# Two transformer layers on one core: the first unit's norm and transposes moved ahead of the weight folds

## The chip, the cores and the metric

The kernel runs on one core of one Trainium2 chip. The metric is device time in microseconds of a whole execution. The five engines are TensorE (PE), VectorE (DVE), ScalarE (ACT), GpSimd (POOL) and SyncE (SP, which issues most of the DMAs). They run their own instruction streams and meet at semaphores.

## The reference

`x` has 16 sequences of 512 tokens with 128 channels. Four sublayers follow one another, each as `x = x + layernorm(f(layernorm(x)))`. What the change touches is the way into the first one:

```python
x = L0_attn_x                                   # (16, 512, 128)
x = x + _layernorm(_L0_attn_ref(_layernorm(x, axis=-1), ...), axis=-1)

# in _L0_attn_ref: 16 heads of 8 channels
q = (x @ Wq + bq).reshape(B, T, H, D)
kv_latent = jax.nn.gelu(x @ Wkd + bkd, approximate=False)
lat = kv_latent[..., :L] + kv_latent[..., L:]
kv = lat @ Wku + bku                            # k and v
attn = softmax(causal(q k^T / sqrt(D)))
out = (attn @ v) @ Wo + bo
```

Then come a mixture of experts with a mixing matrix `mix_w`, a gain and a router (layer 0), a second attention with linear position biases, and a second mixture of experts (layer 1).

## The kernel before

A unit is one sequence: 512 tokens, held as four tiles of 128 tokens by 128 channels (`TT` is 4). `sweep` calls `body(n, turn)` on each engine for n from -2 to 18 in layer 0. One call works on several units at once: it prepares unit n + 2 (norm, transposes, projections), finds the maxima of the scores of unit n + 1, does the attention of unit n, and finishes and routes units n - 1 to n - 3. Each `body` has 16 slots, and the place of each piece of work in an engine's stream is given by `if slot == ...` lines; so the order is written out by hand. Unit 0 is prepared in the call with n = -2, unit 1 in a call with n = -1, whose other half (the maxima of unit 0) comes after it.

The way of a unit through its preparation, with the lines of before: VectorE takes statistics of x (L543, L548) and stores the negated mean (L586); GpSimd adds the epsilon (L672) and raises to the power -0.5 with a tile full of -0.5 (L677); VectorE normalises (L553); TensorE transposes four tiles through an identity matrix (L262); ScalarE copies them out of PSUM (L448); TensorE multiplies by `wkd` (L269), ScalarE applies the gelu (L451); TensorE makes q (L275), then k (L282), then v (L293), and ScalarE copies each out (L424, L441). One PSUM bank, `misc`, serves all of these in turn. GpSimd and VectorE split q and k into three bf16 parts (L684, L690, L598, L695); SyncE writes the parts to `stack_dram` (L777, six DMAs for a unit) and loads them back as `q_stack` and `k_stack` (L820, L821, four DMAs of 512 KB). The maxima (L229, L234 on TensorE, L509 on VectorE) need that load.

Ahead of the first `body` stands a prologue on each engine:

- SyncE issues the load of units 0 and 1 of x (L1963, semaphore `x_first`), every second of the 33 constants (L1965), the load of the other 14 units (L1966), waits for all constants (`all_loaded`), writes constant rows to `stack_dram` (L840, L841, six DMAs), and waits for `token_set`.
- ScalarE issues the other constants (L2002).
- VectorE zeroes the two halves of `k_stack` that no load writes (`zero_keys`), waits for all constants, writes some tables of token numbers (`route_rows_vector`), then does the vector part of the weight folds (`fold_vector`: biases and gains are taken into `bo`, `be1`, `mix` and the router, and the row means of five weights are taken out), and waits for `folded`.
- TensorE waits for all constants, does three small products for the folds (`fold_tensor`), and waits for `folded`.
- GpSimd zeroes `v_aug` and sets its ones (`set_values`), waits for all constants and for `folded`.

The folded weights are used by the output projection (`wo`), by the mixing product and by the router, which unit 0 reaches in calls with n = 1 and later. No product of a unit's preparation reads one.

```python
        @block.tensor
        def _(pe):
            pe.wait_ge(*all_loaded)
            fold_tensor(pe, nc, W)
            pe.wait_ge(W.folded, 1)
```

```python
            if slot in (6, 8) and ahead and has(n + 2):
                which = 0 if slot == 6 else 1
                dve.wait_ge(A.rest_ready, 2 * (now + 2) + which + 1)
                v.tensor_copy(A.part[:, which, 1, :], A.rest[:, :]).then_inc(A.mid_ready, 1)
```

## Time and profile before

| | us |
|---|---|
| three runs | 2535.46, 2536.85 and 2537.53; median 2536.85 |
| the profiled execution, its own time | 2535.24 |
| its span | 2533.4 |
| TensorE matmuls busy | 2073.4 (82% of the span) |
| VectorE busy | 1733.2 (68%) |
| ScalarE busy | 1458.5 (58%) |
| GpSimd busy | 1066.7 (42%) |

The span runs from the first instruction to the last that the profile shows; the execution's own time is 1.8 us longer. Busy shares are averages over the whole span. They say nothing of the first 60 us, in which the engines mostly wait for one another. That stretch is read from the timeline: each row has the start, the time taken, the engine and line, the operation, what it writes and reads, and in brackets how long the engine had been idle and what ended that. An engine's name with a q (SPq, ACTq) is its instruction queue issuing a DMA. "PEld" are TensorE's weight loads.

### The profile page before, as it was taken

What the parts mean: (1) busy time and instruction counts of PE and PEld (TensorE: products, weight loads), DVE (VectorE), ACT (ScalarE), POOL (GpSimd) and SP (SyncE); (2) the same over time, 40 slices, a digit from 0 to 9 for tenths busy, and PEclk for the clock granted to TensorE, in tenths of its full rate; (3) what the DMA queues carried; (4) which work ended last, traced back from release to release, by engine and by line L of the source; (5) the groups of instructions that cost most, each with busy time, mean ns of one, the idle gap of its engine ahead of it and who ended that gap; (6) DMA issues with size and microseconds to landing.
All of it is one profiled execution on the core that took longest, in us unless ns stands there. A gap on an engine that the chain in (4) does not pass through costs nothing. (4 is left out here: it accounts for less than half of the span.)

```text
span 2533.4 us, 62753 instructions
## 1 busy us (share of the span) xinstructions
PE 2073.4 (82%) x17604; PEld 1333.0 (53%) x17788; DVE 1733.2 (68%) x5209; ACT 1458.5 (58%) x3386; POOL 1066.7 (42%) x1223
## 2 busy tenths in 40 slices
PE   4899999898999964999947889988889899379940
PEld 1455555554555543999933555554545554267730
DVE  4877777676777732555537788888888886345567
ACT  1467666565666650777722566665666666256644
POOL 3112434433434444677751113333333332556655
PEclk9999999999999985999968999999999999689975
DMA  7332233332223215222233343334333440433345
GB/s 194 76 77 65 73 94 96 90 88 75 74 74 90 67 62 115 63 69 68 67 100 94 98 101 100 101 106 118 103 91 98 109 105 22 112 90 91 89 137 173
DMA packets 215149, 235.25 MB, mean 93 GB/s; under 512 B 30652, under 2 KB 194812, under 8 KB 206556
## 3 DMA queue, kind: packets, MB, share of 16 engines
q1 hardware_dynamic: 193980, 195.59, 29.4%
q0 software_dynamic: 17088, 35.29, 4.6%
q8 instruction: 132, 2.16, 0.4%
q10 hardware_dynamic: 3824, 1.17, 0.2%
q14 instruction: 125, 1.02, 0.1%
HBM read 129.29 MB, written 105.03 MB: 92 GB/s over the span
## 5 line engine op out<-in xcount | busy, mean ns | idle before, releaser
L509 DVE TENSOR_REDUCE neg_max<-m_ps 128x1 f32<-128x384 f32 (+3 forms) x1408 | 862.8, 638 | 251.3 <-PE m_ps L234 178.5
L393 ACT ACTIVATE probs<-s_ps 128x1024 f32<-128x1024 f32 (+3 forms) x1024 | 693.8, 703 | 426.2 <-PE s_ps L196 397.1
L234 PE MATMUL m_ps<-k_stack,q_stack 128*128 128x128 bf16 (+3 forms) x1984 | 488.7, 302 | 0.0
L196 PE MATMUL s_ps<-q_stack,k_stack 128*128 128x384 bf16 (+3 forms) x1928 | 471.8, 296 | 0.0
L194 PE MATMUL s_ps<-ident_sb,causal_sb 128*128 128x128 bf16 x2048 | 410.0, 221 | 41.4 <-ACT probs L393 21.0
L229 PE MATMUL m_ps<-causal_sb,ident_sb 128*128 128x128 bf16 (+2 forms) x1408 | 352.0, 250 | 96.9 <-DVE neg_max L509 80.1
L212 PE MATMUL o_ps<-probs,v_aug 128*32 128x512 f32 (+3 forms) x4096 | 382.9, 446 | 1.0 <-issue 0.4
L1254 POOL DMA_INDIRECT sorted_in<-route_rows,route_row x256 | 256.5, 1002 | 248.0 <-DVE route_row L1099 154.0
L1522 POOL DMA_INDIRECT token_out<-x_out,x_ids x278 | 297.8, 1071 | 148.4 <-issue 86.0
L1456 ACT ACTIVATE x_hidden<-s_ps,x_tile 128x128 f32<-128x128 f32 x828 | 243.6, 366 | 117.9 <-PE s_ps L1423 80.5
L229 PEld LDWEIGHTS m_ps<-causal_sb,ident_sb 128*128 128x128 bf16 x1408 | 137.6, 98 | 241.9 <-DVE neg_max L509 214.1
L194 PEld LDWEIGHTS s_ps<-ident_sb,causal_sb 128*128 128x128 bf16 x2048 | 197.3, 99 | 121.9 <-ACT probs L393 57.9
L1423 PE MATMUL s_ps<-x_rows_t,x_tile 128*128 128x128 f32 x1656 | 246.4, 285 | 8.2 <-DVE x_rows_t L1483 5.4
L196 PEld LDWEIGHTS s_ps<-q_stack,k_stack 128*128 128x128 bf16 x2048 | 201.2, 98 | 94.5 <-issue 12.0
L1433 PE MATMUL m_ps<-x_tile,x_hidden 128*128 128x128 f32 x1656 | 230.8, 275 | 0.2 <-DVE x_out L1498 0.2
L234 PEld LDWEIGHTS m_ps<-k_stack,q_stack 128*128 128x128 bf16 x2048 | 193.2, 100 | 69.7 <-issue 5.7
L1423 PEld LDWEIGHTS s_ps<-x_rows_t,x_tile 128*128 128x128 f32 x1656 | 209.5, 194 | 26.1 <-DVE x_tile L1488 6.9
L1433 PEld LDWEIGHTS m_ps<-x_tile,x_hidden 128*128 128x128 f32 x1656 | 208.0, 193 | 0.4 <-issue 0.4
L695 POOL TENSOR_TENSOR part<-rest,part 128x512 bf16<-128x512 f32 x64 | 74.5, 1164 | 233.9 <-DVE part L598 233.9
L1496 DVE SCALAR_TENSOR_TENSOR x_ids<-x_rows,x_tile 128x1 uint32<-128x1 f32 x278 | 75.8, 273 | 126.2 <-PE m_ps L1433 122.0
L1465 ACT ACTIVATE x_tile<-x_weights 128x643 f32 (+1 forms) x139 | 104.0, 748 | 68.2 <-issue 34.7
L212 PEld LDWEIGHTS o_ps<-probs,v_aug 128*32 128x32 f32 x4096 | 81.2, 108 | 111.2 <-issue 59.5
(211 smaller groups left out, 2810.8 us busy)
## 6 DMA issues: line engine op xcount, KB each, us to landing
q_stack<-stack_dram SPq DMA_DIRECT2D x64, 512.0 KB
k_stack<-stack_dram SPq DMA_DIRECT2D x64, 512.0 KB
stack_dram<-part SPq DMA_DIRECT2D x64, 384.0 KB
x_rows<-sorted_in SPq DMA_DIRECT2D x278, 65.0 KB
stack_dram<-part SPq DMA_DIRECT2D x64, 256.0 KB
stack_dram<-part SPq DMA_DIRECT2D x64, 128.0 KB
route_shared<-token_out SPq DMA_DIRECT2D x16, 512.0 KB, 4.2
last_got_sb<-token_out SPq DMA_DIRECT2D x16, 512.0 KB, 4.1
```

The lines of the kernel that those rows point to most:

```text
L194: mm(bank[:, 0:P], W.causal[:, :], W.ident16[:, :], start=True, stop=False, skip_group_check=True)
L196: last = mm(bank[:, 0:T - kt * P], A.k_stack[:, cur, half, pair, kt * P:(kt + 1) * P], A.q_stack[:, cur, pair, kt * P:T], start=False, sto ...
L212: last = mm(W.o_ps[32 * c:32 * c + 32, kt * P:T], A.v_aug[:, buf, kt, 4 * j + c, :], A.probs[:, g % 4, half, 0:T - kt * P], start=(kt == 0 ...
L229: mm(bank[:, :, keys - P:keys], W.ident16[:, :], W.causal[:, :].unsqueeze(1).to_broadcast([P, heads, P]), start=True, stop=False, skip_gro ...
L234: last = mm(bank[:, h - h0, :], A.q_stack[:, nxt, pair, qt * P:(qt + 1) * P], A.k_stack[:, nxt, half, pair, 0:keys], start=False, stop=(h ...
L393: do(A.probs[:, g % 4, :, 0:T - kt * P], W.s_ps[:, 2 * (g % 2):2 * (g % 2) + 2, 0:T - kt * P], ACT.Exp, scale=SCALE).then_inc(A.probs_read ...
L509: v.tensor_reduce(A.neg_max[:, ph, qt, h0:h0 + heads], W.m_ps[:, g % 2, 0:heads * (qt + 1) * P].rearrange("p (h k) -> p h k", h=heads), AX ...
L1254: pool.indirect_dma_start(W.sorted_in, bass.IndirectOffsetOnAxis(ap=R.row[:, turn, t, j:j + 1], axis=0), R.rows[:, turn, t, :], None).then ...
L1423: last = mm(W.s_ps[:, i, f * P:(f + 1) * P], X.tile[:, (k + 1) % 8, f * P:(f + 1) * P], X.rows_t[:, i, :], start=True, stop=True)
L1433: last = mm(W.m_ps[:, i, 0:C], X.hidden[:, (k - 1) % 4, f * P:(f + 1) * P], X.tile[:, (k - 1) % 8, F + f * C:F + (f + 1) * C], start=(f == ...
L1456: last = nc.scalar.activation(X.hidden[:, (k + 1) % 4, f * P:(f + 1) * P], W.s_ps[:, i, f * P:(f + 1) * P], func, bias=X.tile[:, (k + 1) % ...
L1522: pool.indirect_dma_start(W.token_out, bass.IndirectOffsetOnAxis(ap=X.ids[:, b:b + 1], axis=0), X.out[:, b, :], None).then_inc(X.out_writt ...
```

## The change

TensorE: `fold_tensor` moves from the prologue to slot 2 of the first call (n = -2), behind the transposes of unit 0; the wait for `folded` moves to the beginning of the call with n = 0. VectorE: the first half of `zero_keys` stays ahead; the second half, the token tables and `fold_vector` with its wait move to slot 2 of the first call, behind the norm of unit 0. GpSimd: sets the tile of -0.5 with a memset of its own, so that this constant is not loaded, and no longer waits for constants or folds. ScalarE: runs one gelu on 64 numbers into a tile that nobody reads (`warm`), behind its wait for the constants. The rest is bookkeeping of semaphores (`v_zeroed` is merged into `v_set`, `rows_set` counts to 2). With one constant fewer, the constants behind it in the list change between SyncE's and ScalarE's queue.

```diff
@@ attention_tensor
+        if layer == 0 and isinstance(n, int) and n == 0:
+            pe.wait_ge(W.folded, 1)
         for slot in range(SLOTS):
...
             if slot == 2 and ahead and has(n + 2):
                 free = project_x()
+            if slot == 2 and layer == 0 and isinstance(n, int) and n == -2:
+                fold_tensor(pe, nc, W)
...
             if slot == 11 and isinstance(n, int) and n == -2:
-                pe.wait_ge(A.v_set, layer + 1)
+                pe.wait_ge(A.v_set, 2 * layer + 3)
@@ attention_vector
                 normalise(A.xn, x_in)
+            if slot == 2 and layer == 0 and isinstance(n, int) and n == -2:
+                zero_keys(nc, A, 1)
+                dve.wait_ge(*W.all_loaded)
+                route_rows_vector(dve, nc, W)
+                fold_vector(dve, nc, W)
+                dve.wait_ge(W.folded, 1)
@@
-def zero_keys(dve, nc, A):
-    nc.vector.memset(A.k_stack[64:P, :, 0, :, :].bitcast(F32), 0.0)
-    nc.vector.memset(A.k_stack[0:64, :, 1, :, :].bitcast(F32), 0.0).then_inc(A.rows_set, 1)
+def zero_keys(nc, A, half):
+    rows = slice(64 - 64 * half, P - 64 * half)
+    nc.vector.memset(A.k_stack[rows, :, half, :, :].bitcast(F32), 0.0).then_inc(A.rows_set, 1)
@@ attention_sync
-                sp.wait_ge(A.rows_set, 1)
+                sp.wait_ge(A.rows_set, 2)
@@ sandwich
-        (W.upto, W.partition, W.numbers, W.regions, W.minus_half) = (constant(name, consts[name]) for name in
-            "upto partition numbers regions minus_half".split())
+        (W.upto, W.partition, W.numbers, W.regions) = (constant(name, consts[name]) for name in
+            "upto partition numbers regions".split())
+        W.minus_half, W.warm = sb(ctx, "minus_half", [P, 8]), sb(ctx, "warm", [64, 1])
@@ tensor
             pe.wait_ge(*all_loaded)
-            fold_tensor(pe, nc, W)
-            pe.wait_ge(W.folded, 1)
@@ scalar
             act.wait_ge(*all_loaded)
+            nc.scalar.activation(W.warm[:, :], W.bkd[:, :], ACT.Gelu)
@@ vector
-            zero_keys(dve, nc, A)
-            dve.wait_ge(*all_loaded)
-            route_rows_vector(dve, nc, W)
-            fold_vector(dve, nc, W)
-            dve.wait_ge(W.folded, 1)
+            zero_keys(nc, A, 0)
@@ gpsimd
+            nc.gpsimd.memset(W.minus_half[:, :], -0.5).then_inc(A.v_set, 1)
             set_values(pool, nc, A, 0)
-            pool.wait_ge(*all_loaded)
-            pool.wait_ge(W.folded, 1)
+            pool.wait_ge(A.v_set, 3)
```

How this moves the instructions at the start of the program. TensorE before (the names are those of the tiles; `xn` is the normalised x, `s_ps` and `misc` are PSUM banks):

```order
L1783 MATMUL s_ps<-wo_sb,columns_sb 128x128 [waits constants_loaded]
L1784 MATMUL s_ps<-mix_sb,columns_sb 128x128
L1785 MATMUL s_ps<-router_sb,columns_sb 128x8
L262 MATMUL misc<-ident_sb,xn 128x128 [waits xn_ready,folded]
L262 MATMUL misc<-ident_sb,xn 128x128 x3
L269 MATMUL misc<-xn_t,wkd_sb 64x512 [waits xnt_ready]
L275 MATMUL misc<-xn_t,wq_sb 128x512 [waits xnt_ready,gelu_ready]
```

and now:

```order
L262 MATMUL misc<-ident_sb,xn 128x128 [waits xn_ready,constants_loaded]
L262 MATMUL misc<-ident_sb,xn 128x128 x3
L1793 MATMUL s_ps<-wo_sb,columns_sb 128x128
L1794 MATMUL s_ps<-mix_sb,columns_sb 128x128
L1795 MATMUL s_ps<-router_sb,columns_sb 128x8
L269 MATMUL misc<-xn_t,wkd_sb 64x512 [waits xnt_ready]
L275 MATMUL misc<-xn_t,wq_sb 128x512 [waits xnt_ready,gelu_ready]
```

The three fold products stand behind the transposes, and the transposes wait for the constants and the norm, no longer for the folds.

VectorE before, from the end of the fold to the first cast of the parts:

```order
L1812 TENSOR_SCALAR wo_sb<-wo_sb,row_means_sb 128x128 x2
L639 MEMSET route_seen 128x7 [waits folded]
L543 BN_STATS stats<-x_sb 128x6 [waits x_first]
L543 BN_STATS stats<-x_sb 128x6 x3
L548 BN_AGGR mean_var<-stats 128x2 [waits xn_stats]
L548 BN_AGGR mean_var<-stats 128x2 x3
L586 TENSOR_SCALAR minus_mean<-mean_var 128x4 [waits xn_var]
L553 TENSOR_SCALAR xn<-x_sb,minus_mean,rstd 128x128 [waits mean_kept,xn_rstd]
L553 TENSOR_SCALAR xn<-x_sb,minus_mean,rstd 128x128 x3
L598 CAST part<-rest 128x512 [waits rest_ready] x2
```

VectorE now, from its first memset to the first cast of the parts (L608 is L598 of before; the fold's rows between its first and its last are left out in the second piece):

```order
L657 MEMSET k_stack 64x3x2048
L649 MEMSET route_seen 128x7
L547 BN_STATS stats<-x_sb 128x6 [waits x_first]
L547 BN_STATS stats<-x_sb 128x6 x3
L552 BN_AGGR mean_var<-stats 128x2 [waits xn_stats]
L552 BN_AGGR mean_var<-stats 128x2 x3
L590 TENSOR_SCALAR minus_mean<-mean_var 128x4 [waits xn_var]
L557 TENSOR_SCALAR xn<-x_sb,minus_mean,rstd 128x128 [waits mean_kept,xn_rstd]
L557 TENSOR_SCALAR xn<-x_sb,minus_mean,rstd 128x128 x3
L657 MEMSET k_stack 64x3x2048
L1861 TENSOR_SCALAR token_first_sb<-partition_sb 128x1 [waits constants_loaded]
```

```order
L1822 TENSOR_SCALAR bo_sb<-bo_sb,row_means_sb 128x128 [waits fold_step]
L1822 TENSOR_SCALAR be_sb<-be_sb,row_means_sb 128x128
L1822 TENSOR_SCALAR mix_sb<-mix_sb,row_means_sb 128x128
L1822 TENSOR_SCALAR wo_sb<-wo_sb,row_means_sb 128x128 x2
L608 CAST part<-rest 128x512 [waits rest_ready,folded]
L608 CAST part<-rest 128x512 [waits rest_ready]
```

Before, both memsets, the token tables and the whole fold stood ahead of the first BN_STATS; now they stand between the norm and the cast.

## Rows read from the trace of the kernel before

**Rows 1.** The page, busy time of each engine and its share of the span.

```profile
PE 2073.4 (82%) x17604; PEld 1333.0 (53%) x17788; DVE 1733.2 (68%) x5209; ACT 1458.5 (58%) x3386; POOL 1066.7 (42%) x1223
```

**Rows 2.** Timeline, 0 to 14 us, GpSimd and VectorE; start us, us, engine, line, operation.

```profile
0.75 5.22 POOL L653 MEMSET v_aug<- 128x6144 f32 x1 [0.29 <-POOLq L2122]
...
2.10 5.18 DVE L646 MEMSET k_stack<- 64x6144 f32 x1 [1.97 <-issue]
...
8.60 5.18 DVE L647 MEMSET k_stack<- 64x6144 f32 x1 [1.32 <-issue]
```

**Rows 3.** Timeline, 4 to 26 us, SyncE's DMA issues.

```profile
4.20 0.43 SPq L1965 DMA_DIRECT2D minus_half_sb<-in_minus_half  x1
...
9.71 0.43 SPq L1965 DMA_DIRECT2D columns_sb<-in_be  x1
...
14.17 8.34 SPq L840 DMA_DIRECT2D stack_dram<-in_q_rows  x1
...
25.08 0.59 SPq L841 DMA_DIRECT2D stack_dram<-in_k_rows  x1
```

**Rows 4.** Timeline, 14 to 20 us, TensorE and VectorE: the folds.

```profile
14.18 0.28 DVE L1851 TENSOR_SCALAR token_first_sb<-partition_sb 128x1 f32<-128x1 f32 x3 [0.40 <-DMA columns_sb<-in_be]
...
14.20 0.79 PE L1783 MATMUL s_ps<-wo_sb,columns_sb 128*128 128x128 f32 x2 [14.20 <-DMA columns_sb<-in_be]
...
15.21 0.43 PE L1785 MATMUL s_ps<-router_sb,columns_sb 128*128 128x8 f32 x2
...
15.76 0.29 DVE L1795 TENSOR_TENSOR bo_sb<-bo_sb,s_ps 128x128 f32<-128x128 f32 x1 [0.70 <-PE s_ps L1785]
...
19.10 0.47 DVE L1812 TENSOR_SCALAR wo_sb<-wo_sb,row_means_sb 128x128 f32<-128x128 f32 x2
```

**Rows 5.** Timeline, 19 to 26 us: the first unit's norm and transposes.

```profile
19.62 0.28 DVE L543 BATCH_NORM_STATS2 stats<-x_sb 128x6 f32<-128x128 f32 x1
...
21.39 0.21 POOL L672 TENSOR_SCALAR rstd<-mean_var 128x4 f32<-128x4 f32 x1 [14.93 <-DVE mean_var L548]
...
22.76 1.11 DVE L553 TENSOR_SCALAR xn<-x_sb,minus_mean,rstd 128x128 f32<-128x128 f32 x4 [1.55 <-POOL rstd L677]
...
24.02 1.09 PE L262 MATMUL misc<-ident_sb,xn 128*128 128x128 f32 x4 [8.37 <-DVE xn L553]
```

**Rows 6.** Timeline, 25 to 33 us, ScalarE and TensorE.

```profile
25.19 1.28 ACT L448 ACT_TABLE_LOAD   x1 [25.06 <-PE misc L262]
...
26.49 0.60 ACT L448 ACTIVATE xn_t<-misc 128x512 f32<-128x512 f32 x1
...
27.10 1.28 ACT L451 ACT_TABLE_LOAD   x1
...
27.23 1.94 PE L269 MATMUL misc<-xn_t,wkd_sb 128*64 128x512 f32 x2 [2.12 <-ACT xn_t L448]
...
29.94 2.07 PE L275 MATMUL misc<-xn_t,wq_sb 128*128 128x512 f32 x2 [0.77 <-ACT gelu L451]
```

**Rows 7.** Timeline, 33 to 58 us: the first unit's parts, its load, first maxima.

```profile
34.68 0.43 DVE L598 CAST part<-rest 128x512 bf16<-128x512 f32 x1 [10.81 <-POOL rest L690]
...
36.42 5.04 SPq L777 DMA_DIRECT2D stack_dram<-part  x6
...
44.48 0.49 SPq L820 DMA_DIRECT2D q_stack<-stack_dram  x1
...
57.07 0.61 PE L229 MATMUL m_ps<-causal_sb,ident_sb 128*128 128x512 bf16 x1 [1.99 <-DMA k_stack<-stack_dram]
```

**Rows 8.** Windows; us, each engine's busy us, granted clock, DMA share, GB/s.

```profile
29.00:30.00 1.00, 0.23 (x2) 0.06 (x1) 0.00 (x0) 0.68 (x1) 0.00 (x0) 1.00 0.00 0
...
1330.00:1393.00 63.00, 50.22 (x325) 21.60 (x331) 50.12 (x108) 18.75 (x34) 7.10 (x9) 0.82 0.35 95
```

**Rows 9.** Groups by line and form, 190 to 700 us: total us, mean ns of one.

```profile
L269 PE MATMUL misc<-xn_t,wkd_sb 128*64 128x512 f32 x20 | 10.7, 618 | 0.0
...
L275 PE MATMUL misc<-xn_t,wq_sb 128*128 128x512 f32 x20 | 10.2, 592 | 0.0
```

More of the change, by code:

```diff
@@ L111, in __init__ @@
             "y_full y_ready y_stats y_var y_rstd y_normed".split())
-        (self.x_ready, self.xn_eps, self.y_eps, self.v_zeroed, self.v_set, self.rows_set, self.rows_written) = (sem(name) for name in
-            "x_ready xn_eps y_eps v_zeroed v_set rows_set rows_written".split())
+        (self.x_ready, self.xn_eps, self.y_eps, self.v_set, self.rows_set, self.rows_written) = (sem(name) for name in
+            "x_ready xn_eps y_eps v_set rows_set rows_written".split())
 def max_schedule():
@@ L640, in attention_vector @@
     sweep(dve, body, -2 if layer == 0 else -3)
[L643 to L647 removed]
+def zero_keys(nc, A, half):
+    rows = slice(64 - 64 * half, P - 64 * half)
+    nc.vector.memset(A.k_stack[rows, :, half, :, :].bitcast(F32), 0.0).then_inc(A.rows_set, 1)
 def set_values(pool, nc, A, layer):
[L653 to L654 removed]
+    nc.gpsimd.memset(A.v_aug[:, :, :, :, :], 0.0).then_inc(A.v_set, 1)
+    pool.wait_ge(A.v_set, 2 * layer + 2)
     nc.gpsimd.memset(A.v_aug[:, :, :, :, D:D + 1], 1.0).then_inc(A.v_set, 1)
```

4 lines of the change are left out of this document (1 added, 3 removed).

## Prediction

> **What bounds the kernel now.** I read the page first, then the timeline of the first 60 us, then windows of DMA and clock, and groups by form. On the page TensorE is busy for 82% of the span [rows 1]. That is the steady state, and this change leaves it alone. What it touches lies before the first maxima of unit 0, at 57.07 us [rows 7], and there the reader should see one serial chain in which most engines wait. VectorE zeroes half of k_stack, sits 1.3 us, zeroes the other half until 13.78 [rows 2]. The constants land at 14.18. TensorE makes the fold products from 14.20 to 15.64, and VectorE ends the fold at 19.57 [rows 4]. Only then comes the norm of unit 0: statistics from 19.62, GpSimd's rstd from 21.39, xn from 22.76 to 23.87, transposes from 24.02 to 25.11 [rows 5]. ScalarE then needs a table before it can copy: 1.28 us of load and 0.60 us of copy, and wkd's product starts at 27.23 [rows 6]. From there product, copy, split, write and load follow each other up to the first maxima. x for unit 0 was asked for first of all, and GpSimd was done with v_aug soon after 5.97 [rows 2]: nothing but the order of the streams holds the norm behind the fold.
>
> **The change, part by part.**
>
> *The norm goes ahead.* VectorE's first memset ends at 7.28. If the same pause of 1.3 us follows as before [rows 2], statistics start at 8.6. From first statistic to last xn took 23.87 - 19.62 = 4.25 us, GpSimd's part in it included [rows 5], so xn is ready at 12.9, or at 11.6 without the pause. That is before the constants (14.18), among them the identity matrix. So the transposes no longer wait for VectorE: they wait for the constants.
>
> *Constants.* One load fewer stands in SyncE's queue. It took 0.43 us to issue [rows 3], and the last constant, issued at 9.71, is one of those behind it. If its landing moves as much as its issue, the constants are there at about 13.75; if other loads decide, at 14.18 as before. The constants behind it also change queues, so a small loss is as possible. I take 13.9, and keep 13.6 and 14.4 as ends.
>
> *TensorE.* Transposes from 13.9, 1.09 us [rows 5], then the three fold products, 15.64 - 14.20 = 1.44 us [rows 4]; with two handoffs of a few hundredths wkd's product starts at 16.5, in place of 27.23 [rows 6]. The copy is not later than that: ScalarE's load of the gelu table stands ahead of its wait for constants, the small gelu is done soon after them, and the Copy follows the last transpose at 15.0 with its 0.60 us. So both table loads of before [rows 6] leave this chain. The first had cost 1.28 us on it; the second stood beside wkd's product and cost nothing. The fold products cost some 0.8 us, since the copy would be ready at 15.7: a small price paid on TensorE to clear VectorE.
>
> *The sum.* 27.23 - 16.5 = 10.7 us.
>
> *What moved behind.* VectorE must be back for the first cast of q's parts, which started at 34.68 [rows 7] and is now due at 24.0. After xn at 12.9 comes the second memset, 5.18 us [rows 2], to 18.1; the token tables ran from 14.18 to 15.06 (the fold's first row at 15.76 had been waited for 0.70 us) [rows 4], so 0.9 us, to 19.0; the fold from its first row at 15.76 to 19.57 [rows 4], 3.8 us, to 22.8. Its TensorE products (done at 16.5) and the constants are there long before. So the fold ends 1.2 us ahead of the cast and costs nothing. That cover is thin: with one more pause of 1.3 us it is gone, and with pauses of 2.0 and 1.3 us the cast is about 2.1 us late, and with it everything behind. Behind the cast on VectorE stand k's cast and unit 1's statistics; GpSimd, then SyncE wait for the cast.
>
> *SyncE.* `token_set` comes at 19.0 in place of about 15. SyncE was stuck in issuing the first constant row from 14.17 to 22.51, behind the load of x, and had its six rows out at 25.67 [rows 3], so this wait ends before it is asked for. The first parts of q were written from 36.42 [rows 7], now from 25.7, just as SyncE comes free. The rows' data were through before 29, when the DMA share was 0 [rows 8]; q's parts now share that time. But the load waits for k's parts too, and the last of the six issues ended only at 36.42 + 5.04 = 41.46, now 30.8, with all else through. It costs nothing; at worst, if that traffic is pushed on past 29, I put it at 1 us. The load of k_stack (L821) needs `rows_set` 2, given at 18.1 and asked for at 33.8.
>
> *GpSimd.* The memset of 128 by 8 values costs some 0.1 us ahead of v_aug; GpSimd then waits for statistics anyway.
>
> *Two engines at once.* In rows 2 the memset of k_stack takes 5.18 us beside GpSimd's memset and 5.18 without it: no sign of a clash. The Trainium skill ("SBUF — State Buffer", who interferes with whom) says that a VectorE instruction with two SBUF inputs, and one that reads SBUF in a two-port mode, shuts GpSimd out while it lasts. By that rule the end of the fold, which now lies near GpSimd's cast and subtraction of q at 22 to 24 us, would cost up to two of its instructions of 0.3 us, 0.6 us in all, where the rows alone give nothing.
>
> Removed waits are 10.7 us in sum. The first load then starts at 44.48 - 10.7 = 33.8 and the first maxima at 46.4. From there on no engine waits for anything that is tied to the start of the program: x for units 2 to 15 was asked for at 10 us and all DMA was quiet by 29 [rows 8]. So the whole kernel is shifted. Against the profiled execution's own time: 2535.24 - 10.7 = 2524.5. That execution was 1.6 us below the median of the three runs, so against the median 2536.85 - 10.7 = **2526.2 us**, 0.42% faster. From no change a measurement of this kernel can tell about 0.2%, 5 us.
>
> **Rivals.**
>
> *The fold comes late.* The pauses "issue" of 1.97 and 1.32 us [rows 2] are not explained by the trace, and VectorE's early stream now has more and shorter instructions. For it: they are there in an early stretch. Against: in the later fold, from 14 to 20 us, there was none. It gives 10.7 - 2.1 = 8.6 us, with a clash of 0.6 us 8.0 us: 2528.9.
>
> *TensorE's clock rises earlier.* In the first 57 us wkd's product took 1.94 and q's 2.07 us [rows 6]; later two such instructions take 2 x 618 = 1.24 and 2 x 592 = 1.18 us [rows 9]. The early ones are what 1.2 GHz gives, the later ones 2.4 GHz, though the granted clock in the windows is the full one in both. Before, TensorE had idled 0.8 to 8 us between its pieces there. Now transposes, fold and wkd's product stand back to back, for some 4.5 us. If that raises the clock, unit 0 gains 0.7 us on wkd and 0.9 on q; k's product ends while GpSimd is still at q's parts, so it gives nothing. 10.7 + 1.6 = 12.3 us: 2524.5. Against: before, q's product came only 0.77 us behind wkd's and was no faster for it [rows 6]. The Trainium skill ("TensorE: Matmul & The Clock Gate", part 1) has it that sustained work raises the clock, and that the moment differs from run to run; so it speaks for this rival.
>
> *The gain is swallowed.* A queue that isn't shown in full holds the load back: the parts, or the load of q_stack and k_stack, come on top of the load of x and the rows. For it: q's parts now start while that traffic is still on. Against: it is over 5 us before the load starts. It would have to hold back more than 5.6 us: 2533.
>
> *Slower.* All later stages fall at other moments against TensorE's throttle. Between 1330 and 1393 us, just after an idle stretch, the granted clock was 0.82 with TensorE busy for 50 of 63 us [rows 8]; at the full clock that is some 50 x 0.18 = 9 us less. Were two more such stretches to be caught at the lower level, 18 us, the kernel would be 7 us slower: 2544. It decides from 16 us of added matmul time on. Against: such stretches follow idle TensorE, and those move along with the shift.
>
> That the change doesn't do what it says would be a Copy that still loads a table behind the gelu. In the order of ScalarE's instructions no Copy behind a gelu has a load ahead of it, now or before; if one had, it would cost 1.28 us less the 0.8 us that the copy is ahead of the fold products, about 0.5 us, within the range.
>
> **How the numbers follow.** Forecast 0.64; late fold 0.13; clock rises 0.13; swallowed 0.07; slower 0.03. Forecast's own ends: constants at 13.6 or 14.4 make it 11.0 or 10.2, and the median of a few runs moves by 1 us. The range goes from the clock case with early constants and 1 us of scatter, 2536.85 - 12.6 - 1 = 2523.2, rounded down to 2523, to the late fold with late constants and 1 us of scatter, 2528.9 + 0.5 + 1 = 2530.4. The swallowed and the slower case lie outside. Faster by over 0.2% hold the first three cases, 0.90; within 0.2% the fourth, 0.07; slower 0.03.
>
> **What would show it.** In the profile after: statistics of unit 0 on VectorE at 7.3 to 8.6 us; transposes right at the constants' landing, 13.6 to 14.4, waiting for a DMA and not for xn; one table load on ScalarE near 9 us and none before the first Copy; wkd's product at 16.5 behind the fold products; the last row of the fold before 24, and the cast of q waiting for GpSimd's `rest`, not the other way round; first maxima at 46.4. The forecast is wrong if xn comes after the constants, if the cast waits for the fold, if the first maxima are not 10 to 11 us earlier, or if they are and the end of the span is not.

## The result, and the profile after

The changed kernel took 2529.45 us, median of 20 runs (2526.18 to 2536.38), against 2535.32 for the kernel before (20 runs beside them, 2530.08 to 2540.39). The ratio is 0.9981, 95% interval 0.9974 to 0.9989: 4.8 us less, at least 2.8 and at most 6.6. Measured once more, on another chip (after_again below), it was 0.9978 (0.9969 to 0.9987), 5.6 us (3.3 to 7.8). The sign was forecast, the size was not: 10.7 us, and 2526.2 us with 2523.0 to 2530.4 as its range. The median lies within that range; the gain itself is less than half of the forecast one (4.8 of 10.7). The profiled execution took 2528.87 us, 6.4 us less than the one of before.

From the page of the kernel after, its span and the busy times that answer to [rows 1]:

```profile
span 2527.1 us, 62937 instructions
...
PE 2084.8 (82%) x17788; PEld 1334.9 (53%) x17788; DVE 1734.1 (69%) x5209; ACT 1456.1 (58%) x3386; POOL 1066.3 (42%) x1224
```

The stage that changed, from the timeline of the kernel after (start, us, engine, line, operation, in brackets the idle time ahead and what ended it). It answers to [rows 2, 4, 5, 6] and the first half of [rows 7]:

```profile
7.33 0.28 DVE L547 BATCH_NORM_STATS2 stats<-x_sb 128x6 f32<-128x128 f32 x1
...
8.99 0.22 POOL L682 TENSOR_SCALAR rstd<-mean_var 128x4 f32<-128x4 f32 x1 [2.50 <-DVE mean_var L552]
...
9.90 0.87 SPq L1977 DMA_DIRECT2D x_sb<-in_x  x1
...
10.37 1.11 DVE L557 TENSOR_SCALAR xn<-x_sb,minus_mean,rstd 128x128 f32<-128x128 f32 x4 [1.45 <-POOL rstd L687]
...
12.70 5.18 DVE L657 MEMSET k_stack<- 64x6144 f32 x1 [1.22 <-issue]
...
15.72 9.06 SPq L850 DMA_DIRECT2D stack_dram<-in_q_rows  x1
...
15.75 1.11 PE L262 MATMUL misc<-ident_sb,xn 128*128 128x128 f32 x4 [15.75 <-DMA columns_sb<-in_g]
...
16.66 0.63 PE L1793 MATMUL s_ps<-wo_sb,columns_sb 128*128 128x128 f32 x2
...
16.90 0.60 ACT L452 ACTIVATE xn_t<-misc 128x512 f32<-128x512 f32 x1 [0.97 <-PE misc L262]
...
17.88 1.97 PE L269 MATMUL misc<-xn_t,wkd_sb 128*64 128x512 f32 x2
...
22.00 0.48 DVE L1822 TENSOR_SCALAR wo_sb<-wo_sb,row_means_sb 128x128 f32<-128x128 f32 x2
...
24.18 1.15 POOL L700 TENSOR_TENSOR rest<-full,part 128x512 f32<-128x512 f32 x1
...
25.43 0.43 DVE L608 CAST part<-rest 128x512 bf16<-128x512 f32 x1 [2.96 <-POOL rest L700]
```

VectorE takes the statistics at 7.33, right behind its first memset, and xn is ready at 11.48. The transposes wait for a DMA, as forecast, but the last constant comes at 15.73, not at 13.9: 1.5 us later than in the kernel before, although one load fewer stands in the queue. From there TensorE does what was forecast: fold products behind the transposes, wkd's product 2.13 us behind their start in place of 3.21. It starts at 17.88 in place of 27.23, 9.35 us sooner. The last row of the fold ends at 22.48, and the cast of q's parts waits 2.96 us for GpSimd's `rest`: in this profile the cover held, with room (in the second profile of the same kernel it did not, see after_again).

The second half of [rows 7], with SyncE's last issue of a constant row ahead of it:

```profile
27.36 0.59 SPq L851 DMA_DIRECT2D stack_dram<-in_k_rows  x1
...
28.08 4.92 SPq L787 DMA_DIRECT2D stack_dram<-part  x6
...
37.62 0.49 SPq L830 DMA_DIRECT2D q_stack<-stack_dram  x1
...
50.40 0.61 PE L229 MATMUL m_ps<-causal_sb,ident_sb 128*128 128x512 bf16 x1 [4.56 <-DMA k_stack<-stack_dram]
```

The first maxima come at 50.40 in place of 57.07. Of the 9.35 us at wkd's product 6.67 are left. They are lost ahead of the stack load, which starts at 37.62 in place of 44.48 (6.86 sooner). SyncE has its constant rows out only at 27.95, and the parts, on their way from 28.08, meet the rest of that traffic. The window that answers to the first of [rows 8], and SyncE's longest waits before 60 us (us in total, times, longest):

```profile
29.00:30.00 1.00, 0.00 (x0) 0.00 (x0) 1.00 (x5) 0.09 (x1) 0.59 (x1) 1.00 1.02 344
```

```profile
SPq L820 <- DMA stack_dram<-part: 9.0, 2, 4.5
```

Where the kernel before had its DMA engines quiet (share 0.00), the kernel after has them full (1.02). The wait for the parts' landing is up to 4.5 us, where it was 2.8. From the first maxima on the rest of the program is shifted, though not evenly: 6.67 us there, 6.4 us at the first scatter of expert results in layer 0 (1014.9 in place of 1021.3), 7.9 us at the first of layer 1 (2228.4 in place of 2236.3), 5.8 us at the last, and 6.3 us at the end of the span.

### The profile page after: what moved, and what is told of

Its sections match the earlier page's. It is cut to its first block and busy times, and to the rows that moved or that the text cites. A ratio compares the mean times of both kernels' runs of the same rounds, so it can differ in the third digit from the quotient of the medians.

```text
span 2527.1 us, 62937 instructions
## 1 busy us (share of the span) xinstructions
PE 2084.8 (82%) x17788; PEld 1334.9 (53%) x17788; DVE 1734.1 (69%) x5209; ACT 1456.1 (58%) x3386; POOL 1066.3 (42%) x1224
## 3 DMA queue, kind: packets, MB, share of 16 engines
q14 instruction: 125, 1.02, 0.1%
## 5 line engine op out<-in xcount | busy, mean ns | idle before, releaser
L234 PE MATMUL m_ps<-k_stack,q_stack 128*128 128x128 bf16 (+3 forms) x2048 | 512.0, 304 | 0.0
L196 PE MATMUL s_ps<-q_stack,k_stack 128*128 128x512 bf16 (+3 forms) x2048 | 504.6, 301 | 0.0
```

The lines of the kernel that those rows point to most:

```text
L196: last = mm(bank[:, 0:T - kt * P], A.k_stack[:, cur, half, pair, kt * P:(kt + 1) * P], A.q_stack[:, cur, pair, kt * P:T], start=False, sto ...
L234: last = mm(bank[:, h - h0, :], A.q_stack[:, nxt, pair, qt * P:(qt + 1) * P], A.k_stack[:, nxt, half, pair, 0:keys], start=False, stop=(h ...
```

## The experiments

One table first; of each kernel the profiled execution: when the last constant had landed (for e12: when the token tables could start), when wkd's product, unit 0's stack load and the first maxima started, how long the results of layer 1's experts took to scatter (first to last start of that instruction), and the ratio to the kernel before on the same chip with its 95% interval.

| kernel | constants | wkd | load | maxima | layer 1 | ratio |
|---|---|---|---|---|---|---|
| before | 14.2 | 27.2 | 44.5 | 57.1 | 202.9 | |
| before_again | 14.2 | 27.2 | 44.5 | 56.6 | 203.4 | 1.0001 (0.9991 to 1.0010) |
| after | 15.7 | 17.9 | 37.6 | 50.4 | 205.0 | 0.9981 (0.9974 to 0.9989) |
| after_again | 15.1 | 17.3 | 36.7 | 49.2 | 205.1 | 0.9978 (0.9969 to 0.9987) |
| e1_split | 15.3 | 17.5 | 35.6 | 48.2 | 205.1 | 0.9960 (0.9946 to 0.9974) |
| e2_x_late | 13.4 | 15.5 | 33.7 | 46.3 | 205.9 | 0.9958 (0.9944 to 0.9971) |
| e3_memset_only | 15.0 | 28.0 | 45.3 | 58.0 | 204.7 | 1.0015 (1.0005 to 1.0025) |
| e4_split_x_late | 13.7 | 15.9 | 33.0 | 45.8 | 205.3 | 0.9971 (0.9957 to 0.9986) |
| e5_no_warm | 14.8 | 18.1 | 35.7 | 48.5 | 205.8 | 0.9989 (0.9978 to 1.0000) |
| e6_late_fold | 16.1 | 18.2 | 45.2 | 57.8 | 206.4 | 1.0013 (1.0003 to 1.0023) |
| e7_warm_only | 14.8 | 26.5 | 43.7 | 56.4 | 203.3 | 0.9996 (0.9983 to 1.0008) |
| e8_needed_first | 14.0 | 16.8 | 33.4 | 49.3 | 204.5 | 0.9999 (0.9989 to 1.0009) |
| e9_load_kept | 14.3 | 16.5 | 34.4 | 46.8 | 202.9 | 0.9967 (0.9955 to 0.9979) |
| e10_pool_memset | 14.0 | 27.0 | 44.3 | 56.7 | 204.7 | 1.0007 (0.9998 to 1.0016) |
| e11_kept_x_late | 13.3 | 15.4 | 32.8 | 45.4 | 205.5 | 0.9958 (0.9945 to 0.9970) |
| e12_needed_first_2 | 13.5 | 13.5 | 31.9 | 44.1 | 204.2 | 0.9954 (0.9941 to 0.9968) |
| e13_x_behind | 13.0 | 15.1 | 36.6 | 49.2 | 206.5 | 0.9983 (0.9974 to 0.9992) |

Theory Q (the dealing of the constants to the two queues makes them late) and theory B (the backlog of x and rows holds the load back), each alone and together. **e1_split:**

```diff
         all_loaded = (constants_loaded, 16 * len(loads))
+        loads.insert(10, None)
...
-            for tile, ap in loads[0::2]:
+            for tile, ap in filter(None, loads[0::2]):
```

> The changed kernel, with the constants dealt to SyncE's and ScalarE's queue as they were before (the load of minus_half simply missing). Theory Q (the other dealing puts bo, mix_b and their like into SyncE's queue ahead of the last one-number-a-row loads, and these land late): constants are there at 13.6 to 14.2 us in place of 15.73, wkd's product starts at about 16.0 to 16.4 in place of 17.88, and the first maxima at 48.5 to 49.5 in place of 50.40; the time is 1 to 2 us below the changed kernel's. Rival A (the landing time is an accident of a run): the landing is anywhere between 14 and 16, and the changed kernel and this one can't be told apart.

The constants landed at 15.3 with the old dealing: Q as stated falls. The stack load still came 2.1 us sooner than in the changed kernel, the first maxima 2.2 us, and the time is 10.2 us below the kernel before (6.6 to 13.7), more than the 8.9 us at the maxima. About 1 us of this is TensorE's clock (see below); the rest isn't explained, and e1 and after_again (3.3 to 7.8) can't be told apart for certain.

**e2_x_late:**

```diff
+            if slot == 0 and layer == 0 and isinstance(n, int) and n == -1 and near:   # ScalarE
+                act.wait_ge(A.stack_loaded, LOADS)
+                W.load_x_rest(act)                 # x_sb[:, 4 * TT:, :]
...
-            sp.dma_start(x_sb[:, 2 * TT:, :], x_view[:, 2 * TT:, :]).then_inc(x_rest, 16)
             sp.wait_ge(*all_loaded)
             stack_rows_sync(sp, A, W, 0)
+            sp.dma_start(x_sb[:, 2 * TT:4 * TT, :], x_view[:, 2 * TT:4 * TT, :]).then_inc(x_rest, 16)
```

> The changed kernel, but of x only units 2 and 3 are loaded early, behind the constant rows, and units 4 to 15 (3.1 MB) are loaded from ScalarE's queue once unit 0's stacks have landed. Theory B (the backlog of x and rows holds back the parts and so the stack load): SyncE's first row issue no longer takes 9 us, parts are written from 27.1 at the latest, the stack load starts at about 35.0 to 35.5 in place of 37.62, and the first maxima come at 47.5 to 48.5; the gain at the first maxima against the kernel before is 9 us in place of 6.7. Rival P (the parts' own writes take that long when issued in a row): the load starts at 37 to 37.6 as now. If constants also land earlier (12.5 to 14.5), the bulk of x held them back as well.

```profile
13.35 0.57 SPq L853 DMA_DIRECT2D stack_dram<-in_q_rows  x1
...
23.85 0.43 DVE L611 CAST part<-rest 128x512 bf16<-128x512 f32 x1
...
33.67 0.48 SPq L833 DMA_DIRECT2D q_stack<-stack_dram  x1
...
46.26 0.61 PE L229 MATMUL m_ps<-causal_sb,ident_sb 128*128 128x512 bf16 x1 [2.01 <-DMA k_stack<-stack_dram]
```

B holds: SyncE issues its first row in 0.57 us in place of 9.06, and the stack load starts at 33.67, 3.95 us sooner than in the changed kernel. The constants are part of it: with no bulk behind them they land at 13.35, 2.4 us sooner, of which 1.6 us reach the cast (23.85 in place of 25.43). The other 2.4 us lie between cast and load: 9.8 us, as in the kernel before (34.68 to 44.48), in place of 12.2. The gain at the first maxima is 10.8 us, and the time is 10.7 us lower (7.4 to 14.2). But the cast at 23.85 now has no idle time ahead of it: it waits for VectorE itself (see e9).

**e4_split_x_late** has both edits.

> The edits of e1_split and e2_x_late together. If both theories hold and add up: constants at 13.6 to 14.2 or earlier, stack load from 33.5 to 34, first maxima at 46 to 47, which is what was forecast for the change (46.4), and a time 10 to 11 us below the kernel before if the start carries through to the end. If the time is only 5 to 6 us below although the first maxima are 10 us earlier, a later stage takes the rest back.

First maxima at 45.8; the ratio says 7.4 us (3.6 to 10.9), less than the 11.3 us at the maxima, which lies just beyond its interval.

**e3_memset_only:**

```diff
-            "upto partition numbers regions minus_half".split())
+            "upto partition numbers regions".split())
+        W.minus_half = sb(ctx, "minus_half", [P, 8])
...
+            nc.gpsimd.memset(W.minus_half[:, :], -0.5).then_inc(A.v_zeroed, 1)
             set_values(pool, nc, A, 0)
```

> The kernel before with one edit: the tile of -0.5 is set by a GpSimd memset in place of its load, so that the constants behind it are dealt to the other queues; order of the work as before. Theory Q: constants land at 15.3 to 16 us in place of 14.18, and all that follows is later by as much; first maxima at 58.2 to 58.8 in place of 57.07; time 1 to 2 us above the kernel before. Rival A: landing and first maxima within 0.5 us of the kernel before.

Constants at 15.0 and maxima 0.9 us later; the kernel is slower than the one before, by 3.8 us (1.3 to 6.3). So this part of the change, forecast as 0.3 us of gain, costs. Only 0.9 us of the 3.8 show at the first maxima.

Next the other parts of the change. **e5_no_warm:**

```diff
-            nc.scalar.activation(W.warm[:, :], W.bkd[:, :], ACT.Gelu)
```

> The changed kernel without the small gelu. The step of the prediction: the table load of 1.28 us then stands between the transposes and the copy, so wkd's product starts 3.1 us after the transposes (24.02 to 27.23 before) in place of 2.1 us, and all behind it is 0.9 to 1.1 us later. Theory W (a table load at 9 us holds up the landing of the constants): they land at 14 to 14.5 in place of 15.73. Rival A (the landing differs from run to run by 1 us and more): anywhere from 14 to 16. Rival S (the new order of the streams delays it): 15.3 to 16.

wkd's product starts 3.24 us behind the transposes in place of 2.13. The small gelu is worth 1.1 us on this chain. The constants at 14.8, and at 15.0 in e3, which has no small gelu either, are later than W said (14 to 14.5): the table load alone doesn't make them late. But both are earlier than in all four profiles of kernels that lack the load of minus_half and have the small gelu (after, after_again, e1, e6: 15.1 to 16.1). The time is 2.8 us below the kernel before (0.0 to 5.6), for 8.6 us at the maxima.

**e7_warm_only:**

```diff
             act.wait_ge(*all_loaded)
+            nc.scalar.activation(W.warm[:, :], W.bkd[:, :], ACT.Gelu)
```

> The kernel before with the small gelu alone, behind ScalarE's wait for the constants. Its table load of 1.28 us leaves the chain: wkd's product starts 1.3 us sooner after the transposes (1.9 us behind their start in place of 3.2), first maxima at 55.8 in place of 57.07; time 1.3 us lower, which can hardly be told from nothing. Theory W: the constants land at 15.3 to 16 in place of 14.18 and eat it up. Rival A: anywhere from 13.7 to 15.5.

1.87 us in place of 3.21 from transposes to wkd's product, a gain of 1.3. The constants came at 14.8, not at 15.3 to 16: W falls as the whole cause. It isn't ruled out as a part: without the small gelu the three profiles with that load (before, before_again, e10) have 14.0 to 14.2. In the time the edit can't be seen, as expected.

**e6_late_fold:**

```diff
-                zero_keys(nc, A, 1)
+                for k in range(3):
+                    zero_keys(nc, A, 1)
+                    dve.wait_ge(A.rows_set, k + 2)
```

> The changed kernel with the second memset of k_stack done three times, 2 x 5.2 us more on VectorE ahead of the token tables and the fold. If the cover of 3.0 us that the profile after shows (the cast waits 2.96 us for rest) is all there is: the fold ends at 32.9, the cast of q's parts is 7.4 us late (32.8 in place of 25.43), first maxima 7 us later (57.5), the start is back at that of the kernel before, and the time too (within 0.1%), if a start carries through to the end one to one. If a later stage evens starts out, the time stays 4 to 6 us below the kernel before. The landing of the constants is one more sample: the DMAs are those of the changed kernel.

```profile
24.51 1.15 POOL L702 TENSOR_TENSOR rest<-full,part 128x512 f32<-128x512 f32 x1
...
35.20 0.48 DVE L1824 TENSOR_SCALAR wo_sb<-wo_sb,row_means_sb 128x128 f32<-128x128 f32 x2
...
35.72 0.43 DVE L610 CAST part<-rest 128x512 bf16<-128x512 f32 x1
...
57.80 0.61 PE L229 MATMUL m_ps<-causal_sb,ident_sb 128*128 128x512 bf16 x1 [1.68 <-DMA k_stack<-stack_dram]
```

The row of the cast again has no idle time and `rest` has long been there: the fold is what is late. The cast comes 2.9 us later than expected (35.72 in place of 32.8), as a pause of 1.34 us stood ahead of each added memset. Against the changed kernel the cast is 10.3 us late and the first maxima are 7.4, because the stack load now follows the cast in 9.5 us in place of 12.2: by then the backlog is gone. First maxima at 57.8, where the kernel before has them within 0.7 us, and the time 3.3 us above it (0.8 to 5.8). Here the start that is put back is lost to the end; no later stage evens it out.

**e8_needed_first** (a new layout of the start on top of e2; `first_loads` are the seven constants):

```diff
+            for tile, ap in first_loads[0::2]:
+                sp.dma_start(tile[:], ap).then_inc(first_needed[0], 16)
...
+    eng = nc.gpsimd if half else nc.vector
+    eng.memset(A.k_stack[rows, :, half, :, :].bitcast(F32), 0.0).then_inc(A.rows_set, 1)
...
+            if slot == 8 and layer == 0 and isinstance(n, int) and n == -2:
+                fold_vector(dve, nc, W)
```

> The start laid out anew on top of e2_x_late: the seven constants that unit 0's preparation needs (identity, wkd, wku, wq, three biases) are loaded first on a semaphore of their own, VectorE takes the statistics first of all, the halves of k_stack are zeroed behind xn by VectorE and GpSimd, the fold products stand behind q's product, VectorE's fold behind unit 0's casts. Theory (the constants' landing and VectorE's order bound the start of the changed kernel, the backlog of x the load): transposes at 8.5 to 10, wkd's product at 10.5 to 12, stack load at 28 to 29.5, first maxima at 41 to 42.5, 15 to 16 us ahead of the kernel before; time 14 to 16 us below it if all carries through. Rival D (a stage behind takes it back): first maxima as early, time no more than 10 us below.

```profile
8.87 5.22 POOL L664 MEMSET k_stack<- 64x6144 f32 x1
...
8.96 5.78 DVE L561 TENSOR_SCALAR xn<-x_sb,minus_mean,rstd 128x128 f32<-128x128 f32 x4 [1.45 <-POOL rstd L694]
...
14.89 1.08 PE L262 MATMUL misc<-ident_sb,xn 128*128 128x128 f32 x4 [14.89 <-DVE xn L561]
...
47.33 2.08 PE L293 MATMUL misc<-wku_sb,gelu 64*128 64x128 f32 x8 [0.78 <-ACT full L429]
...
49.34 0.61 PE L229 MATMUL m_ps<-causal_sb,ident_sb 128*128 128x512 bf16 x1
```

This fell, twice over. The four instructions of xn took 5.78 us in place of 1.11: they began beside GpSimd's memset of k_stack, and only when that was done, at 14.09, did they go on. And VectorE's fold, now ahead of unit 1's statistics, makes unit 1 late: its v product ends at 49.41, and TensorE takes the first maxima only then. The stack load had been issued at 33.4, 16 us before. The maxima of unit 0 are still 7.7 us ahead of the kernel before, and the time is the same (0.2 us, -2.3 to 2.8): the rows show part of the reason, as unit 1's stack load starts at 64.8 in place of 61.2, and unit 4's at 217.1 in place of 221.1, so that 4.0 us are left there. The first maxima of unit 0 measure the start only where unit 1 follows at its old distance.

These eight runs left two things open: why the constants come late without the load of minus_half, and what the layer 1 stage does. **e9_load_kept:**

```diff
-        (W.upto, W.partition, W.numbers, W.regions) = ...
-            "upto partition numbers regions".split())
+        (W.upto, W.partition, W.numbers, W.regions, W.unread) = ...
+            "upto partition numbers regions minus_half".split())
```

> The changed kernel with the load of minus_half kept, into a tile that nobody reads, so that both queues hold the DMAs that they held before. Theory L (the missing load costs in the layer 1 expert stage): from GpSimd's first to last scatter of results in layer 1 it takes 202.5 to 203.5 us in place of 205.1, and the time is 2 us lower than the changed kernel's. Theory Q (the dealing of the constants sets their landing): they land at 14.0 to 14.9 us, first maxima at 48.3 to 49.3. Rival (chance, or the GpSimd memset itself): 204.5 to 206, and a landing anywhere from 14 to 16.

```profile
14.33 1.11 PE L262 MATMUL misc<-ident_sb,xn 128*128 128x128 f32 x4 [14.33 <-DMA columns_sb<-in_be]
...
20.97 0.61 POOL L694 CAST part<-full 128x512 bf16<-128x512 f32 x1 [10.64 <-ACT full L428]
...
21.64 1.25 DVE L1822 TENSOR_SCALAR bo_sb<-bo_sb,row_means_sb 128x128 f32<-128x128 f32 x1
...
21.66 1.15 POOL L700 TENSOR_TENSOR rest<-full,part 128x512 f32<-128x512 f32 x1
...
23.21 0.47 DVE L1822 TENSOR_SCALAR wo_sb<-wo_sb,row_means_sb 128x128 f32<-128x128 f32 x2
...
23.72 0.43 DVE L608 CAST part<-rest 128x512 bf16<-128x512 f32 x1
...
34.42 0.49 SPq L830 DMA_DIRECT2D q_stack<-stack_dram  x1
...
46.77 0.61 PE L229 MATMUL m_ps<-causal_sb,ident_sb 128*128 128x512 bf16 x1 [2.64 <-DMA k_stack<-stack_dram]
```

The constants are there at 14.3, and the first maxima at 46.8: 10.3 us ahead of the kernel before. They are 3.6 us ahead of the first profile of the changed kernel and 2.4 us ahead of its second, which like e9 has the faster products (below); the only edit is a load that nobody reads. The time is 8.4 us below the kernel before (5.3 to 11.4). The rows show where the fold's cover went: GpSimd's cast and subtraction now lie on the end of the fold. VectorE's centring of `bo`, 0.29 us otherwise, takes 1.25, until GpSimd's instruction from 21.66 ends at 22.81. The fold ends at 23.68, and the cast, whose `rest` was there at 22.81, is 0.9 us late.

**e10_pool_memset:**

```diff
+            nc.gpsimd.memset(W.unread[:, :], -0.5)
             set_values(pool, nc, A, 0)
```

> The kernel before with one more GpSimd memset of 128 by 8 values into a tile that nobody reads, nothing else. Theory L: the layer 1 expert stage takes 202.5 to 203.5 us as before, the time is that of the kernel before. Rival G (one more instruction in GpSimd's stream, or the tiles moved by 32 bytes, slows that stage): 204.5 to 206, the time 2 us above.

The constants came at 14.0, as in the kernel before. The stage took 204.7 us and the time is 1.8 us above (-0.5 to 4.0), which are the numbers of rival G. But e9 has such a memset and moved tiles too, and took 202.9 us, so G doesn't hold either.

**after_again** and **before_again** are the two kernels unchanged.

> The changed kernel once more, for the spread of its stages. Constants at 15.73 in the first profile: if Q holds, again 15 to 16.1; first maxima at 49.7 to 50.8; the layer 1 expert stage at 204.5 to 206 if L holds. Ratio to the kernel before 0.998, within 0.0015.

> The kernel before once more, for the spread of its stages. If Q holds, constants at 14.0 to 14.9; if L holds, the layer 1 expert stage at 202.5 to 203.5. Ratio 1.000, within 0.001.

The constants landed at 14.0 and 14.2 with the load, at 15.1 without. The layer 1 stage repeats itself for one kernel (202.9 and 203.4; 205.0 and 205.1) but e10 had 204.7 with the load kept, so L does not hold as stated. In after_again q's product takes 1.13 us in place of 2.07, and the fold meets GpSimd:

```profile
19.66 1.13 PE L275 MATMUL misc<-xn_t,wq_sb 128*128 128x512 f32 x2 [0.77 <-ACT gelu L455]
...
22.27 1.20 POOL L700 TENSOR_TENSOR rest<-full,part 128x512 f32<-128x512 f32 x1
...
22.39 1.36 DVE L1822 TENSOR_SCALAR wo_sb<-wo_sb,row_means_sb 128x128 f32<-128x128 f32 x2
...
23.79 0.43 DVE L608 CAST part<-rest 128x512 bf16<-128x512 f32 x1
```

`rest` is ready at 23.47, the fold ends at 23.75, and the cast has no idle time ahead of it: the sign that the prediction had named for being wrong (the cast waits for the fold) is there in this profile and not in the first.

The row of the layer 1 stage in the changed kernel (instruction, count, duration, first to last start):

```profile
L1532 POOL DMA_INDIRECT token_out<-x_out,x_ids x142: 952/958/1273, 2228.4 to 2433.4; - x142
```

**e13_x_behind:**

```diff
-            sp.dma_start(x_sb[:, 2 * TT:, :], x_view[:, 2 * TT:, :]).then_inc(x_rest, 16)
             sp.wait_ge(*all_loaded)
+            sp.dma_start(x_sb[:, 2 * TT:, :], x_view[:, 2 * TT:, :]).then_inc(x_rest, 16)
```

> The changed kernel with the load of x for units 2 to 15 issued only once the constants have landed. Theory X (the bulk behind them in SyncE's queue holds up the last small loads): constants at 13.2 to 14.0 us as in the two kernels that load x late, in place of 15.1 to 16.1. Rival (the missing load itself, or chance): 14.9 to 16. The backlog stays, so the stack load should gain little: 36 to 37.5, first maxima 48.5 to 50.5.

X holds: 13.0 us with nothing behind the constants. And the backlog, now later, takes most of it back: the load starts at 36.6, 1.0 us before that of the changed kernel (0.1 before that of after_again), for 2.8 us at wkd's product. The time is 4.3 us below the kernel before (2.0 to 6.6), no better than the changed kernel.

**e11_kept_x_late** has the edits of e9 and e2. **e12_needed_first_2** adds to it (besides the seven constants first, as in e8):

```diff
+                if isinstance(n, int) and n == -2:      # TensorE, slot 3, behind project_latent
+                    pe.wait_ge(*W.all_loaded)
+                    fold_tensor(pe, nc, W)
...
+            if slot == 2 and layer == 0 and isinstance(n, int) and n == -1 and ahead:
+                zero_keys(nc, A, 1)
...
-                sp.wait_ge(A.rows_set, 2)
+                    pe.wait_ge(A.rows_set, 2)           # TensorE, ahead of the first maxima
```

> e9_load_kept and e2_x_late together. Constants at 13.2 to 14.2, stack load at 32.5 to 34, first maxima at 45.3 to 46.5, 11 us ahead of the kernel before; with the load kept the layer 1 expert stage should be 202.5 to 203.5 us if the load is what matters, so that the time is 9 to 11 us below the kernel before. Rival (that stage goes by something else in the program): 204.5 to 206 and 7 to 9 us below.

> e11 with the seven needed constants first on their own semaphore, the fold products behind wkd's product, and VectorE's second memset behind unit 1's xn (its ready count waited for by TensorE at the first maxima), GpSimd having no memset beside VectorE's work. Transposes at 11.6, wkd's product at 13.5, q's cast at 21 to 22.5, stack load at 30.5 to 32, first maxima at 43.5 to 45; time 11 to 13 us below the kernel before. Rival D (GpSimd's cast and subtraction now meet VectorE's fold in full and shut it out, or TensorE waits for the constants at the fold products): wkd's product early, first maxima at 45 to 46.5, no better than e11.

```profile
11.63 1.09 PE L264 MATMUL misc<-ident_sb,xn 128*128 128x128 f32 x4 [11.63 <-DVE xn L563]
...
13.50 1.94 PE L271 MATMUL misc<-xn_t,wkd_sb 128*64 128x512 f32 x2 [0.78 <-ACT xn_t L458]
...
19.30 1.12 PE L284 MATMUL misc<-gelu,wku_sb 64*128 64x512 f32 x2 [0.78 <-ACT full L431]
...
31.87 0.48 SPq L837 DMA_DIRECT2D q_stack<-stack_dram  x1
...
44.07 0.61 PE L231 MATMUL m_ps<-causal_sb,ident_sb 128*128 128x512 bf16 x1 [1.60 <-DMA k_stack<-stack_dram]
```

e11 is 10.6 us below the kernel before (7.6 to 13.9), e12 11.6 us (8.1 to 14.9), with first maxima 11.7 and 13.0 us earlier. These are about the forecast 10.7 us; their intervals overlap with each other and with e2's and e1's, so which is best isn't shown. The layer 1 stage took 205.5 and 204.2 us with the load kept, which ends L.

## Why the prediction was wrong

It failed at two terms of its sum, and both are on the DMA side of the start.

*Constants.* The prediction took 13.9 us, with 14.4 as the late end, from the argument that a queue with one load fewer is done sooner. It was 15.73 and 15.12 in the two profiles of the changed kernel. Over the kernels with the load of x behind them the constants landed at 14.0 to 14.8 with the load of minus_half (before, before_again, e7, e9, e10) and at 14.8 to 16.1 without it (after, after_again, e1, e3, e5, e6); with nothing behind them at 13.0 to 13.7 (e2, e4, e11, e13), and at 14.0 and 13.5 in e8 and e12, where seven of them are loaded first on a semaphore of their own. So the step "one load fewer, sooner" had the wrong sign: 1.85 us against the forecast. That the bulk behind them holds them up is shown by e13; why it holds them up more when the small load is missing isn't. The dealing was ruled out (e1), and GpSimd's memset (e9, e10). The table load was ruled out as the whole cause, but within each group the kernels with the small gelu come later: 14.3 and 14.8 against 14.0 to 14.2 with the load, 15.1 to 16.1 against 14.8 and 15.0 without it. By the means of these groups the small gelu, with its table load, may be worth 0.4 to 0.7 of the 1.5 us by which the landing moved; each group is two to four profiles. One rival stayed untested: with one issue fewer ahead of it, the load of x itself is issued sooner, at 9.90 us (the row above) in place of 10.36 in the kernel before:

```profile
10.36 0.86 SPq L1966 DMA_DIRECT2D x_sb<-in_x  x1
```

So the bulk comes sooner beside small loads that are still on their way. It fits that without the bulk the missing load makes no difference (13.0 to 13.7 without it, 13.3 with it in e11); a kernel that only puts off the issue of x by 0.5 us would settle it.

*SyncE.* The prediction had q's parts sharing their time with the constant rows and put this at nothing, at most 1 us. It was 2.5 us: 9.35 at wkd's product, 6.86 at the stack load. The late constants are part of it, since the rows start behind them. From the first cast to the load it took 12.2 us in the changed kernel (13.0 in after_again), and 9.8 us in the kernel before and in the four kernels that load x late (e2, e4, e11, e12). That shows the backlog as the cause. The rival "swallowed" named this queue and asked it to hold back over 5.6 us; it held back 2.5.

*What was right.* The order of the streams was what held the norm (statistics at 7.33); the transposes wait for the constants; the table load leaves the chain (1.1 and 1.3 us in e5 and e7, forecast 1.28); the fold products cost TensorE little. wkd's product came 2.13 us behind the transposes, 2.6 had been allowed. In sum: 10.7 - 1.85 + 0.5 - 2.5 - 0.2 (the load itself took 12.8 us in place of 12.6) = 6.7, which is the shift of the first maxima. That a start carries through to the end held only roughly: 6.7 there and 6.4 in the profiled execution's own time, 10.8 and 10.7 in e2, 11.7 and 10.6 in e11. The ratio's 4.8 (2.8 to 6.6) lies lower, with 6.7 just beyond its interval; in the second measurement 5.6 (3.3 to 7.8) stands against 7.4 us at the maxima of its own profiles. In e4, e5, e8 and e13 the time shows 3.6 to 7.5 us less than the maxima, each beyond its interval. So of the 5.9 us between forecast and result 4.0 are explained by the start, and 1.9 aren't.

*Late fold.* In the changed kernel there was no pause behind the first memset, and in its first profile the cover was 3 us. But this is luck of the late constants and of the slower products: the token tables start at 17.8 in every kernel that keeps this order on VectorE, behind the second memset, and where `rest` comes early the cast is late, by 0.3 us in after_again and by 0.9 to 1.2 us in e2, e4, e9, e11, e12 and e13. So this rival, given 0.13, did come in part. The second pause, 1.22 us, stood ahead of the second memset.

*Two engines at once.* This was forecast at nothing from the rows alone, and 0.6 us was allowed for it. In e9 one VectorE instruction took 1.25 us in place of 0.29 beside GpSimd's subtraction, and in e8 four took 5.78 in place of 1.11 beside GpSimd's memset. The Trainium skill ("SBUF — State Buffer", who interferes with whom) says that whichever of the two starts first holds the shared ports for its whole instruction, and that `tensor_scalar` is of the kind that wants them; e8 agrees, where GpSimd's row starts at 8.87 and VectorE's at 8.96, and so does after_again (22.27 and 22.39). In e9 VectorE's row starts 0.02 us before GpSimd's and VectorE stood all the same; at that distance the rows don't show who was first. The prediction took only the half of the rule in which VectorE is first and GpSimd waits. Here VectorE stood still, and the fold ended at 23.7 to 23.8 us in e2, e9 and after_again in place of 22.48: 1.2 to 1.3 us where 0.6 had been allowed. Memset beside memset showed no clash [rows 2], and shows nothing for other instructions.

*The clock rival.* In the first profile of the changed kernel it didn't occur: wkd's and q's products took 1.97 and 2.07 us. In after_again, e1, e4, e9 and e11 it did: q's product took 1.12 to 1.13 us, and `rest` started 5.0 to 5.4 us behind wkd's product in place of 6.3. In e12 it came one product later, at k's (1.12 us, the row of 19.30 above). In the kernels in the old order of the work it never did. What the engine did before was the same in the two profiles of the changed kernel: transposes, fold products and wkd's product back to back. The Trainium skill ("TensorE: Matmul & The Clock Gate", part 1) says that the moment at which sustained work raises the clock is another in each run; two profiles of the same changed kernel, one with and one without, agree. It is worth 0.9 to 1.3 us, where 1.6 was forecast.

The granted clock has to be read with care here. Windows of after_again and of the first profile of the changed kernel (as [rows 8]):

```profile
22.00:23.00 1.00, 1.00 (x2) 0.00 (x0) 1.00 (x3) 0.00 (x0) 0.92 (x2) 0.50 1.06 291
33.00:35.00 2.00, 1.29 (x2) 0.28 (x2) 0.00 (x0) 0.57 (x1) 0.00 (x0) 0.50 0.83 290
```

```profile
35.00:37.00 2.00, 1.65 (x2) 0.29 (x2) 0.00 (x0) 0.21 (x1) 0.00 (x0) 1.00 0.27 94
```

In exactly the six profiles with a fast product the granted clock drops to 0.50, the lower of the two levels (1.2 GHz), between 20 and 23 us and is back at 1.00 between 49 and 53 us. In all others it reads 1.00 through these 60 us. Yet unit 1's wkd product takes 1.94 us in both, at 33.71 under 0.50 and at 35.35 under 1.00. So the 1.00 of the first 60 us, which the prediction called the full clock, is not what the slow products got; it takes the short products and the drop behind them to show that the clock had been up.

*What stays open.* Why the missing load delays the constants. And the layer 1 expert stage: 202.9 to 203.4 us in four kernels, 204.2 to 206.5 in all others, alike for two profiles of one kernel, and tied to no edit that was tried. In the changed kernel it took 2.1 us more than in the kernel before, about the 1.9 us left above, and it may be behind some of the 2.6 to 5.8 us by which e3, e5 and e6 are slower than their first maxima say; neither was shown.

## What to carry to other kernels

Work that is moved ahead starts when its slowest input lands, so the DMA queue of the start belongs into the sum: a bulk load issued behind small ones holds them up (13.0 us in e13 against 15.7 and 15.1 in the changed kernel), and what follows it in the queue too (12.2 us from cast to load in place of 9.8). Load first what the first unit needs (in e12 the transposes then start at 11.6 us), put the bulk where nothing waits for it, and look at both the landing and the next issue of the queue. When work is moved on one engine, look at what the other of VectorE and GpSimd does at that moment: their instructions can shut each other out for a whole instruction, and cover counted in idle time is then too short.

## What was not expected of the hardware

A load of 4 KB that nobody reads goes with constants that land at 14.0 to 14.8 us in place of 14.8 to 16.1, and in e9 with first maxima 2.4 us ahead of those of after_again; the ratios, 0.9967 and 0.9978, are too close to tell the two apart. Four VectorE instructions of 1.11 us in all took 5.78 us beside one GpSimd memset of 5.22 us. A granted clock of 1.00 stood over products that took as long as under 0.50. A pause of 1.2 to 1.3 us that nothing in the profile explains stood ahead of each VectorE memset of k_stack that was not the first instruction of its stream, in every order of the streams (before, after, e6, e8, e12), in front of the memset and not behind it.
